# First attention: the key projection moved behind the second block of scores, the output projection in three rounded passes

### Which function is being tuned?

```python
x = x + 0.5 * moe(layernorm(x))
x = x + attention0(layernorm(x))          # the change acts here
x = x + 0.5 * moe(layernorm(x))
x = x + 0.5 * fp4_ffn(layernorm(x))
x = x + attention1(layernorm(x))
x = x + 0.5 * fp4_ffn(layernorm(x))

def attention0(x):                        # x: 8 x 512 x 128, 16 heads of 64
    normed = x * rsqrt(mean(x * x, axis=-1) + EPS)
    q, k, v = split(normed @ W_qkv.T + b_qkv)
    scores = einsum('bqhd,bkhd->bhqk', q, k)
    scores = where(causal_mask, -inf, scores)
    attn = softmax(scores, axis=-2)       # over the queries
    z = einsum('bhqk,bkhd->bqhd', attn, v)
    return z @ W_o.T + b_o
```

### Which lines change?

The key projection of the next group is issued after the second block of scores. The output projection becomes three float32r passes: the weights are split into `woT_hi` and `woT_lo` in the setup; ScalarE's copy of the attended values writes the rounded part `z_hi`, and a new subtraction on VectorE, between the first and the second mask-and-maximum of a group, writes `z_lo`.

```diff
--- before.py
+++ after.py
@@ -71,7 +71,8 @@
         qkvT_lo = sb("qkvT_lo", [P, 3, HD], F32R)
         bqk = sb("bqk", [P, NPR, 3])
         bv = sb("bv", [P, HD])
-        woT = sb("woT", [P, NPR, D])
+        woT_hi = sb("woT_hi", [P, NPR, D], F32R)
+        woT_lo = sb("woT_lo", [P, NPR, D], F32R)
         bo = sb("bo", [P, 1])
         fgT = sb("fgT", [P, F])
         fuT = sb("fuT", [P, F])
@@ -134,7 +135,8 @@
         sums = [sb(f"sums{i}", [P, 2 * TPB]) for i in range(2)]
         rinv = [sb(f"rinv{i}", [P, 2 * TPB]) for i in range(2)]
         vscaled = [sb(f"vscaled{i}", [P, 2 * TPB, DH]) for i in range(2)]
-        zT = [sb(f"zT{i}", [P, S]) for i in range(2)]
+        z_hi = [sb(f"z_hi{i}", [P, S], F32R) for i in range(2)]
+        z_lo = [sb(f"z_lo{i}", [P, S], F32R) for i in range(2)]
         mv = sb("mv", [P, TPB, 2])
         st6 = sb("st6", [P, TPB, 6])
         rstd = sb("rstd", [P, TPB])
@@ -168,7 +170,7 @@
 
         kinds = {
             "moe": "stat dch pch rstd yn yT hi lo logit expl pden srec pool redu rank w3 w3Tp w3T u t h d bc wb acc oT outT",
-            "attn0": "dch stat pch rstd yn yT hi lo vp misc pq pk qe ke s max exp inv vs z zc o oT outT",
+            "attn0": "dch stat pch rstd yn yT hi lo vp misc pq pk qe ke s max exp inv vs z zh zl o oT outT",
             "ffn": "dch stat pch rstd yn yT xq xT g sg u hc0 hc1 hq hT hTc o acc pad",
             "attn1": "dch stat pch rstd yn yT yc pq qc pk kc pv vc s m max exp inv pt ptc o acc",
         }
@@ -201,7 +203,7 @@
                     for g in range(CH // 4)]
             qkv = [([stage[:, Q0 + 4 * g + k, :] for k in range(4)], flat_hi[:, g * S:(g + 1) * S], flat_lo[:, g * S:(g + 1) * S],
                     load["qkv"], 48) for g in range(3 * NPR // 4)]
-            wo = [([stage[:, O0 + 4 * g + k, :] for k in range(4)], woT[:, 4 * g:4 * g + 4, :], None, load["wo"], 16)
+            wo = [([stage[:, O0 + 4 * g + k, :] for k in range(4)], woT_hi[:, 4 * g:4 * g + 4, :], woT_lo[:, 4 * g:4 * g + 4, :], load["wo"], 16)
                   for g in range(NPR // 4)]
             fp4 = [([fstage[0:min(P, F - t * P), (w * FT + t) * P:(w * FT + t + 1) * P] for t in range(FT)], dst, None,
                     setup["fq"], QSTEPS) for w, dst in enumerate((fgT[:, :], fuT[:, :]))]
@@ -898,7 +900,7 @@
             def attend(T, g):
                 pe.wait_ge(s["exp"], T.at(T0 * G0, T0 * (g + 1)))
                 pe.wait_ge(s["vs"], T.at(G0, g + 1))
-                pe.wait_ge(s["zc"], T.at(G0, g))
+                pe.wait_ge(s["zl"], T.at(G0, g))
                 for kt in range(TPB):
                     for h in range(2):
                         last = nc.tensor.matmul(bank[5][h * DH:(h + 1) * DH, kt * P:S], vscaled[g % 2][:, 2 * kt + h, :],
@@ -907,10 +909,12 @@
 
             def output(T, g):
                 p = g % NPR
-                pe.wait_ge(s["zc"], T.at(G0, g + 1))
+                pe.wait_ge(s["zl"], T.at(G0, g + 1))
                 if p == 0:
                     pe.wait_ge(s["oT"], T.at(2, g // NPR))
-                nc.tensor.matmul(bank[6][:, :], woT[:, p, :], zT[g % 2][:, :], start=p == 0, stop=p == NPR - 1)\
+                nc.tensor.matmul(bank[6][:, :], woT_hi[:, p, :], z_hi[g % 2][:, :], start=p == 0, stop=False)
+                nc.tensor.matmul(bank[6][:, :], woT_lo[:, p, :], z_hi[g % 2][:, :], start=False, stop=False)
+                nc.tensor.matmul(bank[6][:, :], woT_hi[:, p, :], z_lo[g % 2][:, :], start=False, stop=p == NPR - 1)\
                     .then_inc(s["o"], 1)
 
             def out_transpose(T, n, use, split):
@@ -948,12 +952,12 @@
                         v_group(T, 2, 2 * (g - NPR - 3), misc())
                     if g >= 2 or not first:
                         output(T, g - 2)
+
+                    scores(T, g, 2, first)
+                    scores(T, g, 3, first)
+
                     if more:
                         project(T, g + 1, 1)
-
-                    scores(T, g, 2, first)
-                    scores(T, g, 3, first)
-
                     if g == 0 and first:
                         for j in range(VG // 2, VG):
                             v_group(T, 0, j, j)
@@ -1020,6 +1024,12 @@
                 nc.vector.tensor_tensor_reduce(bank[c % 4][:, 0:w], bank[c % 4][:, 0:w], mask_kq[:, 0:w], -1.0, FAR,
                                                ALU.add, ALU.min, nmax[g % 2][:, m:m + 1]).then_inc(s["max"], 1)
 
+            def split_z(T, g, first):
+                dve.wait_ge(s["zh"], T.at(G0, g + 1))
+                dve.wait_ge(s["o"], T.at(G0, before(g - 1, first)))
+                nc.vector.tensor_tensor(z_lo[g % 2][:, :], bank[5][:, :], z_hi[g % 2][:, :].bitcast(F32), ALU.subtract)\
+                    .then_inc(s["zl"], 1)
+
             def inverse(T, g):
                 dve.wait_ge(s["exp"], T.at(T0 * G0, T0 * (g + 1)))
                 nc.vector.reciprocal(rinv[g % 2][:, :], sums[g % 2][:, :]).then_inc(s["inv"], 1)
@@ -1036,9 +1046,12 @@
                     second = 3 <= g < 3 + VG // 2
                     third = NPR + 3 <= g < NPR + 3 + VG // 2 and not last_turn
 
-                    for i in (0, 1):
-                        for h in range(2):
-                            mask_max(T, g, i, h)
+                    mask_max(T, g, 0, 0)
+                    if g >= 2 or not first:
+                        split_z(T, g - 2, first)
+                    mask_max(T, g, 0, 1)
+                    mask_max(T, g, 1, 0)
+                    mask_max(T, g, 1, 1)
 
                     if g >= 1 or not first:
                         inverse(T, g - 1)
@@ -1084,7 +1097,9 @@
                     if g == NPR + 2:
                         add_out(T, 0)
                 if last_turn:
+                    split_z(T, G0 - 2, first)
                     inverse(T, G0 - 1)
+                    split_z(T, G0 - 1, first)
                     add_out(T, 1)
 
             dve.wait_ge(after("attn0"), 1)
@@ -1125,7 +1140,7 @@
             def copy_z(T, g, first):
                 act.wait_ge(s["z"], T.at(G0, g + 1))
                 act.wait_ge(s["o"], T.at(G0, before(g - 1, first)))
-                nc.scalar.activation(zT[g % 2][:, :], bank[5][:, :], ACT.Copy).then_inc(s["zc"], 1)
+                nc.scalar.activation(z_hi[g % 2][:, :], bank[5][:, :], ACT.Copy).then_inc(s["zh"], 1)
 
             def evac(T, n):
                 act.wait_ge(s["o"], T.at(G0, (n + 1) * NPR))
```

### What did one profiled run look like?

One profiled execution on the slowest core, in us unless ns is written; L12 is line 12 of the kernel. 1 busy time (PEld: TensorE's weight loads), 2 busy tenths in 40 slices (PEclk: granted clock), 3 DMA queues, 4 the chain that ended last, 5 costly groups with the idle time before them and its releaser, 6 DMA issues. The chain is left out here.

```text
span 1551.6 us, 23144 instructions
## 1 busy us (share of the span) xinstructions
PE 1367.3 (88%) x6058; PEld 779.7 (50%) x6058; DVE 968.2 (62%) x2990; ACT 792.0 (51%) x2041; POOL 346.1 (22%) x555
## 2 busy tenths in 40 slices
PE   6999999799999999999999699999966767886675
PEld 4555555445545454555544355555534445654443
DVE  4455556366666666666665345555569995658996
ACT  4444445256666666666666344444544443444442
POOL 2111102012111111121111111010136651015663
PEclk9999999899999999999999899999988898988987
DMA  6000000000000000000000000000000000000001
GB/s 182 1 1 1 0 1 1 1 1 1 1 1 1 1 1 2 0 1 1 1 1 1 1 1 1 1 0 1 1 0 1 0 1 1 1 1 1 1 0 55
DMA packets 13209, 10.32 MB, mean 7 GB/s; under 512 B 1640, under 2 KB 11568, under 8 KB 13104
## 3 DMA queue, kind: packets, MB, share of 16 engines
q1 hardware_dynamic: 13104, 9.15, 2.2%
HBM read 7.05 MB, written 2.10 MB: 6 GB/s over the span
## 5 line engine op out<-in xcount | busy, mean ns | idle before, releaser
L1121 ACT ACTIVATE arena<-bank,nmax 128x512 f32<-128x512 f32 (+3 forms) x512 | 264.0, 529 | 194.0 <-DVE nmax L1020 194.0
L1020 DVE CUSTOM_DVE_ANT_0 bank<-bank,mask_kq 128x512 f32<-128x512 f32 (+3 forms) x512 | 236.3, 524 | 190.2 <-PE bank L895 190.2
L538 DVE SCALAR_TENSOR_TENSOR tbuf<-bank,wb 128x512 f32<-128x512 f32 x256 | 176.8, 691 | 237.4 <-PE bank L771 231.8
L778 PE MATMUL bank<-hbuf,downT 128*128 128x512 f32 x512 | 273.6, 617 | 0.0
L681 ACT ACTIVATE hbuf<-tbuf 128x512 f32<-128x512 f32 x256 | 160.8, 628 | 187.6 <-DVE tbuf L538 181.6
L769 PE MATMUL bank<-yT_hi,upT_hi 128*128 128x512 f32 x256 | 187.4, 732 | 0.0
L895 PE MATMUL bank<-q,k 64*128 64x512 f32 (+3 forms) x1024 | 175.6, 461 | 5.6 <-DVE k L1012 3.9
L1178 POOL TENSOR_TENSOR vscaled<-arena,rinv 128x512 f32<-128x512 f32 x64 | 66.7, 1043 | 459.4 <-DVE rinv L1025 459.4
L904 PE MATMUL bank<-arena,vscaled 128*64 128x512 f32 (+3 forms) x1024 | 151.9, 439 | 0.0
L895 PEld LDWEIGHTS bank<-q,k 64*128 64x128 f32 x1024 | 90.3, 188 | 90.1 <-issue 44.2
L1414 PE MATMUL bank<-fdT,arena 128*128 128x128 f32 x384 | 69.4, 325 | 67.1 <-ACT arena L1353 67.1
(11 more groups left out here) (179 smaller groups left out, 2363.9 us busy)
## 6 DMA issues: line engine op xcount, KB each, us to landing
out_dram<-x_res SPq DMA_DIRECT2D x1, 2048.0 KB, 8.7
arena<-in_L_attn_W_qkv_dram SPq DMA_DIRECT2D x3, 512.0 KB, 9.7
arena<-in_L_ffn_w_down_dram SPq DMA_DIRECT2D x1, 1024.0 KB, 8.3
arena<-in_L_attn_W_o_dram SPq DMA_DIRECT2D x1, 512.0 KB, 6.9
x_res<-in_L_attn_x_dram SPq DMA_DIRECT2D x1, 256.0 KB, 2.8
arena<-in_L_ffn_w_down_dram SPq DMA_DIRECT2D x1, 176.0 KB, 3.0
arena<-in_L_ffn_w_gate_dram SPq DMA_DIRECT2D x2, 64.0 KB, 6.1
arena<-in_L_ffn_w_up_dram SPq DMA_DIRECT2D x2, 64.0 KB, 2.4
```

Source lines behind the costliest of these rows:

```text
L538: nc.vector.scalar_tensor_tensor(tbuf[g % 3][:, :], bank[g % 3][:, :], 0.0, wb[g // CPE % 2][:, :], ALU.max, ALU.mult).then_inc(s["t"], 1)
L778: nc.tensor.matmul(bank[3 + n % 2][:, :], downT[:, c, :], hbuf[g % G % 3][:, :], start=c == 0, stop=c == CH - 1)\
L1020: nc.vector.tensor_tensor_reduce(bank[c % 4][:, 0:w], bank[c % 4][:, 0:w], mask_kq[:, 0:w], -1.0, FAR, ALU.add, ALU.min, nmax[g % 2][:, m: ...
L1121: nc.scalar.activation(prob[g % 2][:, h, ROWS[kt]:ROWS[kt + 1]], bank[c % 4][:, 0:S - kt * P], ACT.Exp, scale=-1.0, bias=nmax[g % 2][:, m: ...
```

### What were the times without the change?

| what | value |
|---|---|
| time, median of 3 runs (lowest to highest) | 1546.84 us (1546.56 to 1550.07) |
| time of the profiled execution; its span | 1553.31 us; 1551.6 us |
| first attention, roughly | 320 to 865 us of the span |
| busy in 320 to 450 us (130 us) | PE 125.97, DVE 81.98, ACT 82.80, POOL 18.77 us |
| TensorE clock granted in 320 to 865 us | 1.00 of full speed |
| L1121 ACT exponential, x512 | 529 ns mean; idle before them 194.0 us, all ended by DVE nmax |
| L1020 DVE mask and maximum, x512 | 524 ns mean; idle before them 190.2 us, all ended by PE scores |
| L913 PE output projection, 2 records each, x128 | 594 ns mean |
| L999 DVE subtraction that makes a low part, 128x512 | 692 ns mean |

### What was expected?

The prediction took an engine chain ending in the second exponential to bound each first-attention group. It summed 0.75 + 0.2 us in 64 groups, less 0.20 us in 32, to 55 us, trimmed to 50: 1597 us, range 1575 to 1611 us.

### Did it help?

The edit cost 2.5% of the run time.

| kernel | median | runs | against the kernel before |
|---|---|---|---|
| before | 1546.86 us | 1546.56 to 1550.07, 4 runs | |
| changed | 1585.57 us | 1584.26 to 1589.33, 4 runs | ratio 1.0249, 95% interval 1.0227 to 1.0272 |

The change costs 38.7 us. In the profiled executions the span goes from 1551.6 to 1583.1 us, 31.5 us more; the profiled execution of the kernel before, at 1553.31 us, was itself slower than its median.

A forecast was written before the change was run, and what follows sets the result against it.

The forecast's parts named there:

- A chain holds the second scores: First attention, each group: second scores wait for the second exponential, which frees their banks; 4.41 us without v groups.
- The gap: Before the second scores: TensorE waits for the second exponential anyway, so moving the key projection out saves nothing there.
- In its new place the projection costs 0.7 to 0.8 us: Between second scores and attend: TensorE has no wait there, so the three key passes add 0.7 to 0.8 us a group.
- The subtraction on VectorE pushes the second exponential back by 0.2 us: Ahead of the second maximum: 692 ns on VectorE, partly hidden behind the query copy, delays the second exponential 0.2 us.
- The wait for the keys: Ahead of the next group's scores: a wait of 0.20 us comes back in the 32 groups without v groups.
- The three rounded passes gain nothing in the gap: Output projection: at best slightly shorter than the old two passes (1.02 us busy), in TensorE's wait, so no gain.
- The rival: Second scores start right behind the output projection; about 0.37 us a group goes, 24 us in all, 1523 us; faster 0.05.

### Why was the prediction right, and which of its terms missed?

The main cause: the key projection, three passes of TensorE in each of the 64 groups, used to run in a stretch in which TensorE had to wait for another engine's exponential anyway, and now runs where TensorE waits for nothing. With the move alone the kernel took 1579.38 us, 30.3 us more than the kernel before measured beside it; with the rounded output passes and the subtraction alone it took 1554.36 us, 5.2 us more. With the move, and with or without the rounded passes, the 61 groups from the third on take 557.5 us where the kernel before takes 529.1 us.

A group has three stretches: from its first block of scores to its second, from there to the attend (the weighted sum over the values), and from there to the next group's first scores. In about half of the groups TensorE also projects a slice of the values in the first two stretches. From the kernel before to the changed kernel the 61 groups went from 270.5 to 255.9 us in the first stretch, which the key projection left, from 113.2 to 161.1 us in the second, which it entered, and from 145.4 to 140.6 us in the third. The steps of the prediction, one by one:

- **A chain holds the second scores: first scores, maximum, exponential, query copy, second exponential.** Right up to its last link. In all four kernels that have no key projection between the two blocks of scores, or only one pass of it, the stretch takes 4.18 us in the regular groups, however much other work TensorE has there. In the kernel before it takes 4.41 to 4.44 us, and there the key projection ended last and not the exponential. The trace shows it: the second exponential was over at 650.99 + 0.69 = 651.68 us, and the scores started 0.37 us later, where they follow 0.14 us behind it in the changed kernel (674.68 + 0.69 to 675.51 us). Up to then TensorE was busy with the last key pass, and the row of the scores has no idle time. What the prediction read was the row of the weight load, idle for 0.36 us until the exponential. The two rows of the matmuls:

```profile
651.73 0.39 PE L880 MATMUL bank<-yT_hi,qkvT_lo 128*128 128x512 f32 x1
...
652.05 1.35 PE L895 MATMUL bank<-q,k 64*128 64x384 f32 x8
```

- **The gap, in which TensorE waits for the second exponential, does not shrink when the key projection leaves it.** Missed by 0.23 to 0.26 us in a group: by so much the old key projection overran the gap. That is 14.7 us in the 61 groups which the forecast did not count.
- **In its new place the projection costs 0.7 to 0.8 us.** Right: 47.9 us in 61 groups, 0.79 us in each. Beside such a slice it is 0.74 us (second scores to attend 2.18 to 2.92 us), alone between scores and attend 0.95 us (1.28 to 2.23 us).
- **The subtraction on VectorE pushes the second exponential back by 0.2 us.** Wrong; in the regular groups it was zero. With and without it that exponential starts 3.35 us after the first scores, since ScalarE's query copy ends only then. Where there is no query copy, in the last group of the stage, the subtraction does push it back, by 0.56 us.
- **The wait for the keys gives 0.20 us back in half of the groups, 6 us in all.** Nearly right: from the attend to the next first scores the 61 groups gave 4.8 us back, 0.27 us in a group without a slice of the values in the middle of the stage and 0.13 us in one at its ends. The idle time that the trace puts down to the keys fell by less, from 3.9 to 1.0 us.
- **The three rounded passes gain nothing in the gap.** Right. In a group with a slice of the values the move alone leaves TensorE idle for 0.39 us ahead of the second scores, the changed kernel 0.54 us: what the passes save goes into the wait.
- **The rival: the exponential does not hold the second scores, and the kernel gets faster, 1523 us.** Excluded: with the key projection gone from there, the second scores still wait for the exponential.
- **Left out: the end of the stage.** It takes 16.1 us in the three kernels that have the subtraction, and 14.1 us in the three without it: 2.1 us more.

So the 61 groups cost 47.9 - 14.7 - 4.8 = 28.4 us, about half of the 55 us that the sum of the prediction gave, and nearly all of the excess comes from two terms: 0.2 us in each group that was not there, and some 0.25 us that came back. By these 28.4 us alone the time would be 1575.3 us, at the very edge of the range. That it lies well inside, at 1585.57 us, is owed to some 10 us outside of these groups, of which the prediction had counted none: that part is luck.

What is not placed: of these 10 us, 2.1 us are the end of the stage. In the three kernels with the rounded passes the time behind the stage is 687.3 to 687.6 us, in the three without them 684.3 to 685.3 us, so 2.0 to 3.3 us more go with the passes, though no instruction was changed there; why, is open. The clock granted in the first 4 us behind the stage does not sort them: it was 0.98 in the kernel before and 0.50 (that is 1.2 GHz) with the passes alone, after an end of the stage with more idle time, but 0.80 with the move alone and 0.86 in the changed kernel. The start and the first two groups together took 1.3 us less in the profiled execution of the changed kernel. The rest, 7 us, lies between the two ways to compare: the medians are 38.7 us apart, the profiled executions 31.5 us.

The Trainium skill's page "Perfetto Trace Analysis", section "Identifying the Most-Contended Engine", says that TensorE's busy share is not a good measure of how close it is to its limit. This case agrees with that, though its share reads too high and not too low: in the kernel before TensorE is busy for 125.97 us of the 130 from 320 to 450 us, and yet two of its passes could be taken out of each group and gave back only 11.1 us in 61 groups, less than half of their 0.46 us a group. The section "Optimization Strategy" of the same page of the Trainium skill says that the same gap repeating on the engine that should be saturated can mean that there is too little room for the next tile to be allocated. This case's trace agrees: the repeated gap of the changed kernel, 0.54 us ahead of the second scores in a group with a slice of the values, is a wait for an exponential to free a bank, as four banks take eight score tiles in a group.

### What carries over to other kernels?

Before moving work of the busiest engine, ask what ends the stretch that it leaves and what ends the stretch that it enters. Here the first ends with another engine's exponential and the second with TensorE itself, so the same three passes cost 0.25 us in one place and 0.74 to 0.95 us in the other. Work that fits into a wait belongs ahead of what ends the wait, and not behind it. And an idle time with a releaser is only an upper bound of what that releaser costs: subtract the releaser's end from the start that followed, and see what else ran up to there. Here 0.37 us lay between the two, 0.23 us of them TensorE's own work.

### What did the runs show of the hardware?

A pass on rounded operands (float32r) of 512 columns starts 0.23 us after the one before it (674.34 to 674.57 us in the changed kernel, at a granted clock of 1.00). The first pass behind a block of float32 scores takes 0.34 us to the next one (676.84 to 677.18 us), and so does the first one behind an idle time (674.00 to 674.34 us). The first float32 block behind a pass starts 0.32 us after it. So in the changed kernel the three passes that stand alone between scores and attend take 0.90 us (676.84 to 677.74 us), where three more passes within a run of passes take 0.70 us. This 0.2 us is nearly all of the difference between the 0.95 us that the moved projection cost alone and the 0.74 us beside a slice of the values. Whether it goes with the change of type or of shape, no run tells apart.

TensorE idle for half a microsecond or more in each group did not lower the granted clock: it was 1.00 from 322 to 879 us of the changed kernel.
